# Gathered rows turned between two layers, and four z tiles moved from ScalarE to VectorE

**Trace summary.** How to read it: one execution, slowest core, us unless ns; L and a number is a source line. 1 busy time by engine, 2 the same in 40 slices (tenths; PEclk the granted TensorE clock), 3 DMA queues, 4 the chain that set the end, 5 groups by cost and what they waited for, 6 DMA issues and landing times.

```text
span 1194.7 us, 19187 instructions
## 1 busy us (share of the span) xinstructions
PE 1039.4 (87%) x6350; PEld 796.3 (67%) x6350; DVE 820.9 (69%) x3133; ACT 666.1 (56%) x1327; POOL 643.8 (54%) x614
## 2 busy tenths in 40 slices
PE   0988888987889999999999999999788887888972
PEld 0667676766767777777777777777566665666652
DVE  3765757577766878777777787877766676666650
ACT  0455645456655566565665656566655555555650
POOL 2712323333345766767777556777533367433565
PEclk9787979789988999999999999999889898988995
DMA  5312222223234443333444334345335544453310
GB/s 143 95 55 82 84 83 83 83 83 84 85 88 124 131 117 110 106 109 104 137 151 118 107 95 124 104 121 178 112 115 141 143 125 115 120 134 86 97 53 22
DMA packets 131669, 126.75 MB, mean 106 GB/s; under 512 B 104863, under 2 KB 107889, under 8 KB 131475
## 3 DMA queue, kind: packets, MB, share of 16 engines
q1 hardware_dynamic: 112372, 96.65, 27.4%
q0 software_dynamic: 19200, 28.89, 10.2%
HBM read 76.68 MB, written 49.57 MB: 106 GB/s over the span
## 4 chain that ended last, share of the span: by engine, by line
PE 74%; ACT 15%; DVE 4%; SPq 2%; DMA 2%; issue 1%; POOL 1%; POOLq 0%; DVEq 0%
PE F L550 33%; PE N L560 23%; PE F L544 8%; PE F L553 5%; ACT z L760 4%; ACT zx L760 3%; ACT ga L724 3%; PE F L601 2%; PE F L590 2%; DMA er<-in_edge_attr 2%; ACT gb L724 1%; ACT state L724 1%; DVE st L893 1%; ACT ha L724 1%; POOL out L492 1%
## 5 line engine op out<-in xcount | busy, mean ns | idle before, releaser
L474 POOL DMA_INDIRECT G<-neigh_table,q_idx x300 | 326.5, 1088 | 188.5 <-issue 85.0
L459 POOL DMA_INDIRECT xg<-in_x,x_idx x200 | 204.2, 1021 | 252.4 <-ACT zx L760 176.0
L940 DVE TENSOR_TENSOR R<-R,N 128x480 f32<-128x480 f32 x200 | 127.5, 651 | 167.6 <-PE N L560 167.6
L760 ACT ACTIVATE z<-R,shift,rstd 128x96 f32<-128x96 f32 x500 | 198.0, 461 | 5.9 <-DVE shift L925 5.9
L724 ACT ACTIVATE ha<-F 97x640 f32<-97x640 f32 x150 | 105.0, 700 | 166.3 <-PE F L544 151.0
L893 DVE BATCH_NORM_STATS2 st<-R 128x6 f32<-128x96 f32 x1000 | 164.5, 242 | 4.0
L492 POOL DMA_INDIRECT out<-R,end_idx x100 | 110.6, 1106 | 99.8 <-DVE R L940 71.8
L544 PE MATMUL F<-ident,z 128*97 128x128 f32 x1000 | 138.8, 290 | 26.0 <-ACT z L760 18.0
L544 PEld LDWEIGHTS F<-ident,z 128*97 128x97 f32 x1000 | 124.1, 177 | 30.2 <-ACT z L760 22.2
L724 ACT ACTIVATE ga<-F 97x640 f32<-97x640 f32 x100 | 70.2, 702 | 118.3 <-PE F L544 66.0
L550 PE MATMUL F<-ha,WS 97*97 97x512 f32 (+1 forms) x400 | 131.9, 444 | 4.1 <-ACT ha L724 4.1
(11 more groups left out here) (130 smaller groups left out, 1692.0 us busy)
## 6 DMA issues: line engine op xcount, KB each, us to landing
R<-in_x SPq DMA_DIRECT2D x40, 480.0 KB, 3.7
out<-R SPq DMA_DIRECT2D x40, 480.0 KB, 2.6
neigh_table<-T SPq DMA_DIRECT2D x60, 240.0 KB, 2.5
TD<-neigh_table SPq DMA_DIRECT2D x60, 240.0 KB, 4.7
x_slots<-xg SPq DMA_DIRECT2D x20, 480.0 KB, 3.6
G<-neigh_table,q_idx POOLq DMA_INDIRECT x300, 3.0
XS<-x_slots SPq DMA_DIRECT2D x20, 240.0 KB, 2.7
R<-x_slots SPq DMA_DIRECT2D x10, 480.0 KB, 3.4
```

The lines of the kernel that those rows point to most:

```text
L459: pool.indirect_dma_start(out=xg[:, u, k, :], out_offset=None, in_=x, in_offset=bass.IndirectOffsetOnAxis(ap=x_idx[:, n * UNIT + k:n * UNI ...
L474: pool.indirect_dma_start(out=G[:, c % GB, k, :], out_offset=None, in_=table[l], in_offset=bass.IndirectOffsetOnAxis(ap=q_idx[:, c * HALF ...
L760: last = nc.scalar.activation(z[:, k, 0:H], rows, to, bias=shift[:, before % 2, col:col + 1], scale=rstd[:, before % 2, col:col + 1])
L940: nc.vector.tensor_tensor(to, rows, Nb[f"N{k}"][:, 0:HALF * H].rearrange("p (t f) -> p t f", f=H), ALU.add).then_inc(done[f"N{k}"], 1)
```

**Starting point.**

| what | value |
|---|---|
| time, median of three | 1192.22 us (1188.16 to 1193.87) |
| the profiled execution: its time, its span | 1196.47 us, 1194.7 us |
| busy share of TensorE (PE), VectorE (DVE), ScalarE (ACT), GpSimd (POOL) | 87%, 69%, 56%, 54% |
| chain that ended last: PE, ACT, DVE | 74%, 15%, 4% |
| granted TensorE clock, mean | 0.917 |

**Reference program.**

```python
h = relu(layernorm(x))
for i in range(3):                       # first network, SAGE
    mean = segment_sum(h[src], dst) / max(degree, 1)
    h = h @ W_self.T + b + mean @ W_neigh.T      # relu after the first two
x = x + h
h = relu(layernorm(x))                   # second network, GIN with edges
msg = relu(h[src] + edge_attr @ W_edge.T + b_edge)
g = (1 + eps) * h + segment_sum(msg, dst)
x = x + relu(g @ W1.T + b1) @ W2.T + b2
```

**Patch.** TensorE turns the first half of z2 ahead of the first half of zx, and the second half of zx (in message turns, the second message matmul) comes after the first layer of the second network. Tiles 6 to 9 of z2 are normalised on VectorE, at the start of its turn, and the semaphore z2_full is split in two. ScalarE's drains follow the new order, and gb is drained ahead of the second sign pass.

```diff
--- before.py
+++ after.py
@@ -62,6 +62,8 @@
 LAYER = (LOAD + 1, LOAD + 12, LOAD + 23)
 LAST = LOAD + 34
 XG, GB = 3, 4
+
+ACT_TILES, DVE_TILES = range(6), range(6, UNIT)
 
 KEPT = tuple((n, LOAD + n - 1) for n in range(EUNITS)) + ((10, 12), (11, 13), (12, 14), (13, 22), (14, 24), (15, 25),
                                                           (16, 26), (17, 35), (18, 36), (19, 37))
@@ -229,7 +231,8 @@
         full = {k: sem(f"{k}_full") for k in (*F, *Nb)}
         done = {k: sem(f"{k}_done") for k in (*F, *Nb)}
         z1_full = sem("z1_full")
-        z2_full = sem("z2_full")
+        z2_act = sem("z2_act")
+        z2_dve = sem("z2_dve")
         zx_full = sem("zx_full")
         shift_ready = sem("shift_ready")
         ln_tick = sem("ln_tick")
@@ -680,6 +683,11 @@
                         pe.wait_ge(done[f"F{k}"], nth(f"F{k}", turn, "h2"))
                         claim(f"N{k}", turn, "first")
                         tall(f"N{k}", h, WS[:, 0:H], H)
+                if second:
+                    pe.wait_ge(z2_dve, before + 1)
+                    pe.wait_ge(z2_act, before + 1)
+                    claim("F2", turn, "z2")
+                    transposes("F2", z2[:, 0:HALF, :])
                 if load is not None:
                     pe.wait_ge(zx_full, 2 * load + 1)
                     claim("F0", turn, "zx0")
@@ -687,11 +695,14 @@
                 if mail is not None:
                     edge_rows(turn, mail, 1)
                 if second:
-                    pe.wait_ge(z2_full, before + 1)
-                    claim("F2", turn, "z2")
-                    transposes("F2", z2[:, 0:HALF, :])
                     claim("F1", turn, "z2")
                     transposes("F1", z2[:, HALF:UNIT, :])
+                    w = W1S if before < PAIRS else W1
+                    for k, (name, g) in enumerate((("F2", ga), ("F1", gb))):
+                        claim(name, turn, "w1")
+                        if before >= PAIRS:
+                            pe.wait_ge(h_mixed, 2 * (before - PAIRS) + k + 1)
+                        wide(name, w[:], g[:], H)
                 if load is not None:
                     pe.wait_ge(zx_full, 2 * load + 2)
                     claim("F0", turn, "zx1")
@@ -699,12 +710,6 @@
                 if mail is not None:
                     messages(turn, mail, 1)
                 if second:
-                    w = W1S if before < PAIRS else W1
-                    for k, (name, g) in enumerate((("F2", ga), ("F1", gb))):
-                        claim(name, turn, "w1")
-                        if before >= PAIRS:
-                            pe.wait_ge(h_mixed, 2 * (before - PAIRS) + k + 1)
-                        wide(name, w[:], g[:], H)
                     pe.wait_ge(done["F2"], nth("F2", turn, "w1"))
                     claim("N0", turn, "second")
                     tall("N0", ga, W2[:], H)
@@ -742,7 +747,7 @@
                 if side:
                     tiles += [("side", k) for k in range(HALF)]
                 if second:
-                    tiles += [("z2", k) for k in range(UNIT)]
+                    tiles += [("z2", k) for k in ACT_TILES]
                 if side:
                     tiles += [("side", k) for k in range(HALF, UNIT)]
                 tiles = iter(tiles)
@@ -760,8 +765,8 @@
                         last = nc.scalar.activation(z[:, k, 0:H], rows, to,
                                                     bias=shift[:, before % 2, col:col + 1],
                                                     scale=rstd[:, before % 2, col:col + 1])
-                        if what == "z2" and k == UNIT - 1:
-                            last.then_inc(z2_full, 1)
+                        if what == "z2" and k == ACT_TILES[-1]:
+                            last.then_inc(z2_act, 1)
                         if what == "side" and k % HALF == HALF - 1:
                             last.then_inc(zx_full, 1)
 
@@ -799,31 +804,29 @@
                     drain("F1", turn, "h2", hb[:], K1)
                 if mail is not None:
                     drain("F2", turn, "msg0", state[0:H, cols(2 * mail)], H)
-                if second:
-                    normalise(9 if side else 4)
+                if side:
+                    normalise(7)
+                if second:
+                    drain("F2", turn, "z2", ga[:], K1)
                 if load is not None:
                     drain("F0", turn, "zx0", state[:, cols(2 * load)], K1)
                 if mail is not None:
                     drain("F0", turn, "ea1", ea[0:H, 1], H, relu=False)
                 if second:
-                    drain("F2", turn, "z2", ga[:], K1)
-                    if side:
-                        normalise(2)
                     drain("F1", turn, "z2", gb[:], K1)
-                    if side:
-                        normalise(3)
+                if side:
+                    normalise(3)
+                if second:
+                    drain("F2", turn, "w1", ga[0:H, :], H)
+                    drain("F1", turn, "w1", gb[0:H, :], H)
                 if load is not None:
                     drain("F0", turn, "zx1", state[:, cols(2 * load + 1)], K1)
                 if mail is not None:
                     drain("F0", turn, "msg1", state[0:H, cols(2 * mail + 1)], H)
-                if second:
-                    drain("F2", turn, "w1", ga[0:H, :], H)
                 if search is not None:
                     act.wait_ge(full["F2"], nth("F2", turn, "spread1"))
                     nc.scalar.activation(beyond[:], F["F2"][0:ETILES, 0:COLS], ACT.Sign, bias=below[:])\
                         .then_inc(done["F2"], 1)
-                if second:
-                    drain("F1", turn, "w1", gb[0:H, :], H)
 
 
         @block.vector
@@ -1016,10 +1019,18 @@
                     look_up(turn, 2 * late + 1, 1)
                     if late == EUNITS - 1:
                         slots_found(turn)
+                if turn:
+                    dve.wait_ge(shift_ready, turn)
+                if second:
+                    if turn >= 2:
+                        dve.wait_ge(full["F1"], nth("F1", turn - 1, "z2"))
+                    for k in DVE_TILES:
+                        last = nc.vector.tensor_scalar(z2[:, k, 0:H], own_rows(before)[:, k, :],
+                                                       rstd[:, before % 2, k:k + 1], shift[:, before % 2, k:k + 1],
+                                                       ALU.mult, ALU.add)
+                    last.then_inc(z2_dve, 1)
                 if unit + 1 < UNITS:
                     dve.wait_ge(full["F1"], nth("F1", turn, "z1"))
-                    if turn:
-                        dve.wait_ge(shift_ready, turn)
                     normalise_first(unit + 1, (turn - 1) % 2)
                 if first and unit >= PAIRS:
                     dve.wait_ge(td2_in, 32 * (unit - PAIRS + 1))
@@ -1086,7 +1097,7 @@
                             last = statistics(XS[:, (2 * sources + u) % GB], 2 * UNIT + u * HALF, HALF)
                     tick(last)
                     if turn >= 2:
-                        dve.wait_ge(z2_full, turn - 1)
+                        dve.wait_ge(z2_act, turn - 1)
                         if sides_normalised(turn - 1):
                             dve.wait_ge(zx_full, sides_normalised(turn - 1))
                     moments(turn % 2, n).then_inc(shift_ready, 1)
```

**Predicted.** TensorE was taken to bound most of the kernel, waiting for ScalarE in twenty of 51 turns. Load turns 42 us plus message and last turns some 20 made 62 us, less 10 for new waits: 1140 us, range 1118 to 1170.

**Outcome.** The kernel now needs 6.3% less time.

The changed kernel takes 1115.92 us (1114.51 to 1119.06) where the kernel before takes 1192.91 us on the same chip: a ratio of 0.9366, with a 95% interval of 0.9333 to 0.9398. That is 77 us less. The forecast was 1140 us with a range of 1118 to 1170, so the direction was right, the gain was half as large again as the 52 us forecast, and the time lies 2 us under the range.

The account below looks back on a forecast made before the run.

Parts of the forecast that it names:

- about 1.1 us more per load turn: Load turns: the clock, down after the first gap, comes back; four first-layer matmuls take 2.34 us against 1.24 at full rate.
- 2.7 + 1.5 us of waits per load turn: Load turns: TensorE's waits for ScalarE's last normalised tiles and for gb go, 2.7 and 1.5 us a turn.
- about 1.0 us for VectorE's extra tiles: Load turns: VectorE takes four tiles ahead of its scans, about 1.0 us, with roughly that slack; 4.2 us net counted.
- forecast at 42 us: Ten load turns: 5.3 us can be given back in each, 4.2 us net, 42 us in all.
- the gap: Load turns: first-layer matmuls, ready earlier with four z tiles less on ScalarE, fill TensorE's first stop, 26.6 us in all.
- the chain that was forecast: Message turns: from ScalarE's tiles through SyncE's queue to the edge rows, whose load takes 5.03 us; the next turn waits.
- seven turns 1.4 us each: Message turns: the chain to the edge rows shortens only by four ScalarE tiles, 1.4 us, in about seven turns.
- three turns 3 us: The three message turns before the sums are loaded: 3 us taken as gain.
- some 20 us: Message turns together with the last turns: a gain of some 20 us.
- The way to the other side: VectorE, 1.0 us more in 50 turns, holds up TensorE's sums; some 40 us recovered, 1202 us; chance of slower 0.04.
- the 10 us that the forecast took off for new waits: Whole kernel: 10 us taken off the 62 us of gains for new waits at the tighter hand-overs.

**Why the gain was larger than forecast.**

A turn is one of the kernel's 51 rounds. In the load turns, 2 to 11, rows gathered for the edges are normalised on ScalarE and turned by TensorE, in two halves; in the message turns, 37 to 46, edge rows are loaded and worked on.

**The main cause is TensorE's clock in the load turns, and it was sized too small.** In turns 2 to 10 the kernel got 61.0 us faster, from 266.62 to 205.62 us; the same 1368 matmuls took 226.49 us before and 192.65 after, so 33.8 us of it is their rate, at a granted clock of 0.86 before and 0.99 after. That this is the clock and not a by-product of the waits was shown by filling TensorE's two stops in each load turn with transposes that are thrown away, in the kernel before: TensorE had more to do, ScalarE's order stayed, and the kernel took 1163.02 us instead of 1193.01, with the nine turns at 238.26 us, 28.4 less, and a clock of 1.00.

**The step that failed** is the term "about 1.1 us more per load turn" for the clock. It was one group of matmuls, 2.34 us instead of 1.24, read in one turn that turned out to be a short one. Measured it is 33.8/9 = 3.8 us a turn. Turns 2, 4 and 6 of before were 33.5 to 33.8 us long at a clock of 0.70 to 0.75, and in turn 6 the matmuls after the stop of 2.66 us ran at half rate for some 17 us, nearly to the end of the turn. The halving fits the two levels 1.2 and 2.4 GHz. This term is what the load turns gave beyond the forecast: over turns 1 to 11 the matmuls took 40.7 us less (275.15 to 234.46), where 11 were forecast, and idle time 28.5 less, where 31 were. The Trainium skill, page "TensorE: Matmul & The Clock Gate", section "HAM oscillation — how this bites in real kernels", describes the pattern for a kernel that waits for a transfer in each round and starts the next one cold; this trace agrees in kind, with a wait of 2.66 us for ScalarE, but not for each turn: turns 2 to 7 were alternately long and short, and after the same stop in turn 8 the next matmuls ran at full rate (1.24 us a group). What makes the clock fall for 17 us in one turn and not in the next, no run here shows.

**The waits were sized nearly rightly.** The prediction took 2.7 + 1.5 us of waits per load turn, less about 1.0 us for VectorE's extra tiles (5.3 us, with the clock, less 1.0 is 4.3 and not the 4.2 it counts; and it took the 1.0 off although it gave VectorE that much slack). Idle time in turns 2 to 10 fell from 40.1 to 13.0 us, 3.0 us a turn, where 3.2 were forecast; what came back is the wait for VectorE's look-up of source rows, 1.7 us in all before and 12.3 after. About half of that is the tiles: with the new order and no tile on VectorE it was 6.1 us. Together the load turns were forecast at 42 us and gave 69.2 in turns 1 to 11.

**The tiles moved to VectorE do nothing for the load turns.** The prediction held the gap to close because first-layer matmuls fill it and because ScalarE has less to do. With the new order alone and all tiles on ScalarE, a load turn takes 22.83 us, against 22.79 with the tiles moved; with the tiles moved alone in the old order the stop stays at 2.7 us and the kernel at 1188.63 us. ScalarE was late because the last five gathered tiles stood behind drains that waited for TensorE. The moved tiles count in the message turns: without them the kernel takes 1137.4 us, and its turns 37 to 47 take 314.31 us in place of 291.15. In the traced executions the kernel before takes 301.73 there and, with the tiles moved alone, 290.88: so in these turns the tiles make the whole gain, and the new order by itself costs 12.6 us.

**The message turns were limited by the chain that was forecast, and gave less.** The prediction named the chain from ScalarE's tiles through SyncE's queue to the edge rows and gave seven turns 1.4 us each, three turns 3 us, and with the last turns some 20 us. The three turns gave 17.6 us, 5.9 each, the seven 1.1 us in all. In those seven TensorE now stands still 28.5 us for the edge rows, where before it stood still 27.1 us for ScalarE's tiles and 4.1 for edge rows. The chain that ended last of the changed kernel, in one of them (start, length, piece; SPq is SyncE issuing loads, er the edge rows):

```profile
842.50 1.13 SPq L392
843.68 4.91 DMA er<-in_edge_attr
848.63 1.30 PE F L547 x5
```

The edge rows are issued behind the loads of the sums and land 4.91 us later, and TensorE, which waited, turns five tiles of them in 1.30 us, where five take 0.71 at full rate. Issuing their first half ahead of those loads took the wait away and gave 17.7 us in the seven turns, and 19 us in all (1096.79 us against 1115.92).

**A loss that was not foreseen** is turn 47: 25.61 us against 17.49. TensorE waits 6.4 us there for sums, which are loaded from a table. A wait of SyncE ahead of that load, in the changed kernel:

```profile
SPq L348 <- DMA out<-R,end_idx: 23.6, 1, 23.6
```

The load of the sums stands in SyncE's program behind a load of rows whose buffer must first be scattered to the output, and that wait is 23.6 us. The kernel before has it too, 21.7 us, but there the sums were issued 10.8 us ahead of turn 47 (1095.04, the turn at 1105.84), and here as it begins (1017.16 and 1017.20). So it seems that the turns got shorter than the scatter allows, and part of the gain was given back; this was read from the two traces and not tried.

**The way to the other side**, that VectorE becomes what TensorE waits for and the kernel takes 1202 us, did not come: the 25 turns without gathered rows kept their length (459.18 and 457.86 us), so 1.0 us more on VectorE cost nothing there.

Turns 37 to 47 thus gave 10.6 us (17.6 and 1.1, less 8.1) where some 20 were forecast, and the 10 us that the forecast took off for new waits cover that. The load turns, 69.2 us in place of 42, are what carried the time below the range.

**What to carry to other kernels.**

Read the granted clock turn by turn before a stop of the matmul engine is priced: here a stop of 2.66 us was followed by 17 us at half rate in one turn and by full rate in another, so a single turn is no sample. Filling a stop with matmuls that are thrown away is a cheap test of how much of it is clock. And when an engine is late, look at what its program waits for ahead of the late work: reordering it alone gave 56 us here, while taking four of the 20 tiles of a load turn off it alone left the kernel's time as it was, within what can be told.

**What was not expected of the hardware.**

- After the stop of 2.66 us in turn 6 of the kernel before, TensorE worked from 208.5 to about 218 us with no recorded idle time and stayed at half rate all the while (groups of 2.34, 2.34, 2.28 and 2.35 us); the same groups at full rate take 1.24 to 1.29 us. In turn 8 the same stop was followed by full rate.
- The same program, with the same stops, had load turns at 0.70 to 0.75 and at 0.91 to 0.96 of the clock, one after the other in turns 2 to 7, and three at 0.94 behind them. With the stops filled all turns from 3 to 10 were 26.5 us.
- Adding 300 transposes to the ten load turns made the kernel 30 us faster.
